# Two-layer attention and mixture kernel: split products with float16 halves instead of rounded 32-bit halves

**Profile.** How to read it: one execution, slowest core, us unless ns; L and a number is a source line. 1 busy time by engine, 2 the same in 40 slices (tenths; PEclk the granted TensorE clock), 3 DMA queues, 4 the chain that set the end, 5 groups by cost and what they waited for, 6 DMA issues and landing times.

```text
span 1724.3 us, 27901 instructions
## 1 busy us (share of the span) xinstructions
PE 1685.7 (98%) x10527; PEld 1154.8 (67%) x10527; DVE 1026.2 (60%) x2137; ACT 950.5 (55%) x1261; POOL 306.2 (18%) x402
## 2 busy tenths in 40 slices
PE   6999999999999999999999999999999999999998
PEld 2222222222227888888888989889898888888887
DVE  7532233343338756765557778767997876575554
ACT  6999999999995222422245444544444432242222
POOL 2112212212200000000015345534443100000000
PEclk9999999999999999999999999999999999999999
DMA  4010100000210020000000000000000200300000
GB/s 135 15 25 14 25 16 17 19 20 14 72 46 1 1 98 1 1 0 1 0 1 1 1 1 2 1 1 1 2 1 26 74 1 13 112 12 13 13 13 25
DMA packets 33697, 35.91 MB, mean 21 GB/s; under 512 B 3271, under 2 KB 30494, under 8 KB 33566
## 3 DMA queue, kind: packets, MB, share of 16 engines
q1 hardware_dynamic: 33566, 34.14, 6.6%
HBM read 22.07 MB, written 4.19 MB: 15 GB/s over the span
## 4 chain that ended last, share of the span: by engine, by line
PE 79%; ACT 10%; issue 7%; DVE 2%; DMA 0%; POOL 0%; ACTq 0%; SPq 0%; DVEq 0%
ACT a_probs L620 9%; PE a_out L394 7%; PE f_h L861 7%; PE f_ypsum L863 7%; PE f_ypsum L861 7%; PE f_ypsum L862 7%; PE f_h L863 7%; PE f_h L862 7%; PE a_scores L742 4%; PE d_outs L861 4%; PE d_outs L862 4%; PE d_outs L863 4%; PE d_banks L861 3%; PE d_banks L863 3%; PE d_banks L862 3%
## 5 line engine op out<-in xcount | busy, mean ns | idle before, releaser
L620 ACT ACTIVATE a_probs<-a_scores 128x1024 f32<-128x1024 f32 x544 | 500.0, 1214 | 6.8 <-PE a_scores L742 6.6
L1212 ACT ACTIVATE f_gelu<-f_h,f_bcol 128x512 f32<-128x512 f32 x256 | 176.5, 690 | 464.9 <-PE f_h L863 452.4
L394 PE MATMUL a_out<-a_probs,a_values 128*32 128x512 f32 (+3 forms) x2560 | 293.6, 540 | 6.5 <-ACT a_probs L620 5.5
L1272 DVE TENSOR_SCALAR f_hh<-f_gelu,f_gates 128x512 fp32r<-128x512 f32 x256 | 124.9, 488 | 236.6 <-ACT f_gelu L1212 235.3
L1709 ACT ACTIVATE d_score<-d_dist,d_nksq 128x512 f32<-128x512 f32 x128 | 92.8, 725 | 217.3 <-DVE d_dist L1852 215.4
L1274 DVE SCALAR_TENSOR_TENSOR f_hl<-f_gelu,f_gates,f_hh 128x512 fp32r<-128x512 f32 x256 | 192.3, 751 | 9.2
L742 PE MATMUL a_scores<-a_moving,a_fixed 64*128 64x512 f16 (+3 forms) x1280 | 183.6, 353 | 10.0 <-ACT a_probs L620 4.0
L1746 POOL TENSOR_TENSOR distance_raw<-distance_raw,d_p 128x512 f32<-128x512 f32 x112 | 147.0, 1313 | 191.4 <-ACT d_p L1684 191.3
L634 POOL TENSOR_SCALAR_AFFINE_SELECT a_probs<-a_probs 128x256 f32<-128x256 f32 (+1 forms) x224 | 97.8, 451 | 419.9 <-ACT a_probs L620 417.9
L742 PEld LDWEIGHTS a_scores<-a_moving,a_fixed 64*128 64x128 f16 x1280 | 48.9, 94 | 175.2 <-ACT a_probs L620 121.1
L861 PE MATMUL f_h<-c_xhi,f_w 128*128 128x512 f32 x384 | 155.2, 404 | 1.0 <-DVE f_w L932 1.0
(11 more groups left out here) (238 smaller groups left out, 2977.3 us busy)
## 6 DMA issues: line engine op xcount, KB each, us to landing
f_raw<-in_L_ffn_W SPq DMA_DIRECT2D x24, 512.0 KB, 7.7
a_fixed<-a_moving SPq DMA_DIRECT2D x60, 96.0 KB, 2.3
x<-in_L_attn_a_x SPq DMA_DIRECT2D x7, 512.0 KB, 6.0
out<-x SPq DMA_DIRECT2D x7, 512.0 KB, 2.9
f_raw<-in_L_ffn_W SPq DMA_DIRECT2D x12, 256.0 KB, 4.0
a_fixed<-a_moving SPq DMA_DIRECT2D x60, 32.0 KB, 2.0
f_early_raw<-in_L_ffn_W SPq DMA_DIRECT2D x4, 256.0 KB, 3.4
x<-in_L_attn_a_x SPq DMA_DIRECT2D x2, 256.0 KB, 3.0
```

Source lines behind the costliest of these rows:

```text
L394: mm = pe.matmul(spare[32 * j:32 * j + 32, i % 2, skip:skip + w], values[:, G % 2, kt + tile, j, :], probs[:, u % UR, j % 2, col:col + w], ...
L620: act.activation(probs[:, u % UR], scores[:, 2 * (u % SR):2 * (u % SR) + 2, :], ACT.Exp, scale=HD ** -0.5)\
L1212: act.activation(gel[:, n % HR, :], hps[:, n % 2, :], ACT.Gelu, bias=mix.bcol[:, q, FT * e + j:FT * e + j + 1])\
L1272: dve.tensor_scalar(hh[:, n % HR, :], gel[:, n % HR, :], gate, None, ALU.mult).then_inc(s_hh, 1)
```

**Old kernel.**

| | kernel before |
|---|---|
| profiled execution, time / span | 1726.31 us / 1724.3 us |
| TensorE matmul busy | 1685.7 us (98%) |
| TensorE weight load busy | 1154.8 us (67%) |
| VectorE / ScalarE / GpSimd busy | 1026.2 (60%) / 950.5 (55%) / 306.2 us (18%) |
| exponentials of head attention (L620) | x544, 500.0 us |
| mixture matmuls, 512 columns, all tiles | six forms of x384 and twelve of x64, 3072 in all, 389 to 404 ns each |
| value products of distance attention, 256 columns | three forms of x512, 283 ns each |
| score products of distance attention, 512 columns | three forms of x256, 393 to 410 ns each |
| projections of distance attention | six forms of x32 (512 columns), three of x60 (256 columns) |
| weight load of such a half / of a float16 128 x 128 tile | 188 ns / 99 ns |
| VectorE, 128x512 from SBUF: convert / subtract | 0.42 us / 0.69 us (one of each at 515 us) |
| read from HBM | 22.07 MB |
| granted TensorE clock | 0.999 |

**Reference program.**

```python
x = x + attn_a(layernorm(x))   # 16 heads of 16, causal softmax, q = k = v = input
x = x + ffn(layernorm(x))
x = x + attn_b(layernorm(x))   # q, k, v = x @ W + b (256 x 256); scores = exp(-dist_sq(q, k));
                               # out = softmax(scores) @ v @ Wo + bo, over all 2048 keys
x = x + ffn(layernorm(x))

def ffn(x):                    # 8 experts, W1 256 x 1024, W2 1024 x 256
    pooled = x.mean(axis=1)    # one choice of 2 experts for each batch entry
    top_scores, top_idx = top_k(pooled @ Wr, 2)
    weights = softmax(top_scores)
    h = gelu(einsum('btd,bkdf->bktf', x, W1[top_idx]) + b1[top_idx])
    y = einsum('bktf,bkfd->bktd', h, W2[top_idx]) + b2[top_idx]
    return einsum('bk,bktd->btd', weights, y)
```

**Change tried.** The halves become float16: the normalised columns, the weights, the gated hidden values, queries, keys, values and probabilities. So that they stay in range, operands are multiplied by powers of two and the results multiplied back. For the weights these come from the inputs: during head attention all eight experts are loaded, two at a time, and VectorE takes their largest absolute value; in the last group two transposes, a short chain of small VectorE operations and one matmul turn the maxima into factors on all partitions. The load of the chosen experts' weights follows the last scan. The number, shape and order of the split products stay.

```diff
+    W1, W2, Q, V, H = range(5)
+    COLUMNS = 1024.0
+    DISTANCE_COLUMNS = 8.0
+    PROBS = 4096.0
+    VALUES = 2.0 ** -11
...
+    def load_expert(self, sp, e, mix):
+        if e >= 2:
+            sp.wait_ge(self.s_scan, 2 * (e - 1))
+        sp.dma_start(mix.raw1[:, e % 2], self.pr.W1[e].rearrange("(k p) f -> p k f", p=P)).then_inc(self.s_arrived[e % 2], 16)
+        sp.dma_start(mix.raw2[:, e % 2], self.pr.W2[e].rearrange("(j p) d -> p j d", p=P)).then_inc(self.s_arrived[e % 2], 16)
...
+    def largest(self, dve, out, of):
+        return dve.tensor_reduce(out=out, in_=of, axis=AX.X, op=ALU.max, apply_absolute_value=True)
+
+    def scan(self, dve, e, mix):
+        dve.wait_ge(self.s_arrived[e % 2], 32 * (e // 2 + 1))
+        for i, raw in enumerate((mix.raw1, mix.raw2)):
+            self.largest(dve, self.by_expert[:, i, e:e + 1], raw[:, e % 2].rearrange("p a n -> p (a n)")).then_inc(self.s_scan, 1)
...
+    def clear(self, dve):
+        dve.memset(self.tops[:], 0.0).then_inc(self.s_found, 1)
+
+    def gather(self, dve):
+        w, tops = self.inputs, self.tops
+        dve.wait_ge(self.s_found, 1)
+        dve.wait_ge(self.s_scan, 2 * E)
+        dve.wait_ge(self.pr.s_dw, 4 * 16)
+        dve.wait_ge(self.pr.s_db, 5 * 16)
+        flat = w.all[:].rearrange("p i k n -> p i (k n)")
+        for i in range(2):
+            self.largest(dve, tops[:, i:i + 1], self.by_expert[:, i, :]).then_inc(self.s_found, 1)
+        self.largest(dve, tops[:, 2:3], w.all[:, 2:4].rearrange("p i k n -> p (i k n)")).then_inc(self.s_found, 1)
+        for i in range(2):
+            self.largest(dve, tops[:, 3 + i:4 + i], flat[:, i, :]).then_inc(self.s_found, 1)
+        self.largest(dve, tops[:, 5:6], self.b1[:]).then_inc(self.s_found, 1)
+        self.largest(dve, tops[0:2 * KD, 6:7], w.bias_rows[0:2 * KD, :]).then_inc(self.s_found, 1)
+
+    def turn(self, pe, bank):
+        pe.wait_ge(self.s_found, 8)
+        pe.transpose(bank[0:8, 0:P], self.tops[:], self.pr.ident[:]).then_inc(self.s_turned, 1)
...
+    def read(self, dve, bank):
+        dve.wait_ge(self.s_turned, 1)
+        dve.tensor_reduce(out=self.top[:], in_=bank[0:8, 0:P], axis=AX.X, op=ALU.max).then_inc(self.s_found, 1)
...
+    def choose(self, dve, bank):
+        row, bound, exponent, pair = self.row, self.bound, self.exponent, self.pair
+        dve.wait_ge(self.s_turned, 2)
+        dve.tensor_copy(row[:], bank[0:1, 0:8]).then_inc(self.s_found, 1)
+        dve.wait_ge(self.s_found, 10)
+        dve.tensor_copy(bound[0:1, 0:2], row[0:1, 0:2]).then_inc(self.s_found, 1)
...
+        dve.tensor_scalar(bound[:], bound[:], 2.0 ** -40, None, ALU.max).then_inc(self.s_found, 1)
+        dve.wait_ge(self.s_found, 15)
...
+        dve.tensor_scalar(pair[0:1, 0:5].bitcast(I32), exponent[:], -bits, 268.0 * bits, ALU.mult, ALU.add).then_inc(self.s_found, 1)
+        dve.tensor_scalar(pair[0:1, 5:10].bitcast(I32), exponent[:], bits, -14.0 * bits, ALU.mult, ALU.add).then_inc(self.s_found, 1)
+
+    def spread(self, pe, bank):
+        pe.wait_ge(self.s_found, 18)
+        pe.matmul(bank[:, 0:10], self.pr.ones[0:1, :], self.pair[0:1, :], start=True, stop=True).then_inc(self.s_turned, 1)
...
+    def finish(self, dve, bank):
+        dve.wait_ge(self.s_turned, 3)
...
+        SCAN_LOAD = {9: (0, 1), 13: (2,), 15: (3, 4), 17: (5,), 19: (6, 7)}
+        SCAN_AT = {9: 0, 10: 1, 11: 2, 13: 3, 14: 4, 15: 5, 17: 6, 21: 7}
...
+                for e in SCAN_LOAD.get(job, ()):
+                    scales.load_expert(sp, e, mix)
...
+            sp.wait_ge(scales.s_scan, 2 * E)
...
+                if i in SCAN_AT and c < 3:
+                    scales.scan(dve, SCAN_AT[i], mix)
...
-                if i == LAST:
-                    weights.halves(dve, "q", 0)
-                    weights.halves(dve, "k", 1)
+                if i in SCAN_AT and c == 3:
+                    scales.scan(dve, SCAN_AT[i], mix)
+                if i == LAST - 1:
+                    scales.clear(dve)
+                    scales.gather(dve)
                 if i == LAST + 1:
+                    scales.read(dve, spare[:, 0, :])
+                    scales.choose(dve, spare[:, 0, :])
                     weights.read_biases(dve, spare[:, 0, :])
+                    scales.finish(dve, spare[:, 0, :])
                 if i == LAST + 2:
+                    weights.scale_biases(dve)
+                    weights.halves(dve, "q", 0, scales.query_weights)
+                    weights.halves(dve, "k", 1, scales.query_weights)
                     weights.read_values(dve, spare[:, 1, :])
                     weights.read_product(dve, spare[:, 1, :])
-                    weights.halves(dve, "vo", 2)
+                    weights.halves(dve, "vo", 2, scales.of(scales.V))
...
-                if at == 9:
+                if at == 8:
+                    free(0)
+                    scales.turn(pe, spare[:, 0, :])
+                    reads[0].append((scales.s_found, 9))
+                elif at == 9:
+                    free(0)
+                    scales.turn_row(pe, spare[:, 0, :])
+                    reads[0].append((scales.s_found, 10))
+                elif at == 10:
                     free(0)
                     weights.turn_biases(pe, spare[:, 0, :])
                     reads[0].append((weights.s_bias_b, 1))
+                elif at == 11:
+                    free(0)
+                    scales.spread(pe, spare[:, 0, :])
+                    reads[0].append((scales.s_found, scales.READ))
                 elif at == 15:
                     free(1)
                     weights.turn_values(pe, spare[:, 1, :])
...
-        self.hi = sb("c_xhi", [P, KD, self.RING * 2 * P], F32R)
-        self.lo = sb("c_xlo", [P, KD, self.RING * 2 * P], F32R)
+        self.hi = sb("c_xhi", [P, KD, self.RING * 2 * P], F16)
+        self.lo = sb("c_xlo", [P, KD, self.RING * 2 * P], F16)
...
+    def scale(self, u):
+
+        return Scales.DISTANCE_COLUMNS if u // (NB * TILES // 2) == 1 else Scales.COLUMNS
...
-        act.activation(self.hi[:, :, self.at(u)], bank.rearrange("p (k n) -> p k n", k=KD), ACT.Copy).then_inc(self.s_hi, 1)
+        act.activation(self.hi[:, :, self.at(u)], bank.rearrange("p (k n) -> p k n", k=KD), ACT.Copy, scale=self.scale(u))\
+           .then_inc(self.s_hi, 1)
...
-        dve.tensor_tensor(self.lo[:, :, self.at(u)], bank.rearrange("p (k n) -> p k n", k=KD), self.hi[:, :, self.at(u)].bitcast(F32),
-                          ALU.subtract).then_inc(self.s_lo, 1)
+        dve.scalar_tensor_tensor(out=self.lo[:, :, self.at(u)], in0=bank.rearrange("p (k n) -> p k n", k=KD), scalar=self.scale(u),
+                                 in1=self.hi[:, :, self.at(u)], op0=ALU.mult, op1=ALU.subtract).then_inc(self.s_lo, 1)
...
-        act.activation(self.parts[i][:, 0], self.raw(q, i), ACT.Copy).then_inc(self.s_wh, 1)
+        act.activation(self.parts[i][:, 0], self.raw(q, i), ACT.Identity, scale=self.weight_scale(i)).then_inc(self.s_wh, 1)
...
-        dve.tensor_tensor(lo, self.raw(q, i), hi.bitcast(F32), ALU.subtract).then_inc(self.s_wl, 1)
+        dve.scalar_tensor_tensor(out=lo, in0=self.raw(q, i), scalar=self.weight_scale(i), in1=hi, op0=ALU.mult, op1=ALU.subtract)\
+           .then_inc(self.s_wl, 1)
...
+        dve.tensor_scalar(self.gate_scaled[:, q, :], bank[:, 0:TOPK], scales.of(scales.H), None, ALU.mult).then_inc(self.s_gates, 1)
...
-        hh = sb(f"{st}_hh", [P, HR, CHUNK], F32R)
-        hl = sb(f"{st}_hl", [P, HR, CHUNK], F32R)
+        hh = sb(f"{st}_hh", [P, HR, CHUNK], F16)
+        hl = sb(f"{st}_hl", [P, HR, CHUNK], F16)
...
-                act.activation(gel[:, n % HR, :], hps[:, n % 2, :], ACT.Gelu, bias=mix.bcol[:, q, FT * e + j:FT * e + j + 1])\
+                act.activation(gel[:, n % HR, :], hps[:, n % 2, :], ACT.Gelu, bias=mix.bcol[:, q, FT * e + j:FT * e + j + 1],
+                               scale=pr.scales.hidden)\
...
-                    dve.tensor_scalar(ysb[:, k, :], yps[:, KD * (chunk % 2) + k, :], mix.b2w[:, q, 1, k:k + 1], None, ALU.add)\
+                    dve.tensor_scalar(ysb[:, k, :], yps[:, KD * (chunk % 2) + k, :], pr.scales.result, mix.b2w[:, q, 1, k:k + 1],
+                                      ALU.mult, ALU.add)\
...
-        khi = sb("d_khi", [P, KD, S], F32R)
-        klo = sb("d_klo", [P, KD, S], F32R)
-        vhi = sb("d_vhi", [P, TILES, D], F32R)
-        vlo = sb("d_vlo", [P, TILES, D], F32R)
...
-        phi = sb("d_phi", [P, HR, CHUNK], F32R)
-        plo = sb("d_plo", [P, HR, CHUNK], F32R)
+        phi = sb("d_phi", [P, HR, CHUNK], F16)
+        plo = sb("d_plo", [P, HR, CHUNK], F16)
...
-                dve.tensor_copy(phi[:, n % HR, :], p32[:, n % R, :]).then_inc(s_phi, 1)
+                dve.tensor_scalar(phi[:, n % HR, :], p32[:, n % R, :], Scales.PROBS, None, ALU.mult).then_inc(s_phi, 1)
                 dve.wait_ge(s_phi, n + 1)
```

(114 more changed lines are left out.)

52 lines of the change are left out of this document (32 added, 20 removed).

**After the run.** Change in run time: -3.7%.

The kernel after takes 1663.7 us (median of 4 runs, 1663.65 to 1665.57) against 1728.17 us before; the ratio is 0.9632, 95% interval 0.9615 to 0.9649. The span of the profiled execution fell from 1724.3 to 1661.9 us, by 62.4 us. The runs of the kernel before lie near 1726.4 or near 1728.2 us, so a difference of 2 us to it says nothing.

A forecast was written before the change was run, and what follows sets the result against it. TensorE was taken to bound the kernel from about 520 us on, ScalarE head attention before it. 1728 us less 54 for closer products plus 12 of allowances gave 1686 us, range 1664 to 1718 in 8 of 10 cases.

The forecast's parts named there:

- From 520 us on, TensorE bounds the kernel: Mixtures and distance attention: from about 520 us to the end, TensorE's split products follow each other without a gap.
- 5 to 10 ns of each product is not columns: Split products: float16 halves remove this excess, saving about 31 us in the mixtures and 23 us in distance attention.
- The excess was tied to the 188 ns weight load: Split products: the excess belongs to the 32-bit halves, whose weight load lasts 188 ns against 99.
- 4 us of new waits in distance attention: Distance attention: VectorE's scaled high half costs about 0.1 us more, its share nears 0.82; 4 us allowed.
- 8 us in head attention: Head attention: sixteen scans mostly in VectorE's idle time, 16.8 MB of loads and the chain of factors; 8 us allowed.
- The other side, about 1742 us: Whole kernel: float16 products keep 227 ns, only scans, factors and heavier VectorE work remain; slower was given 0.10.
- The two allowances (12 us): Added costs: 4 us of new waits in distance attention and 8 us in head attention.

**Why the prediction was right, and where its terms were off.**

The main cause of the measured outcome: matmuls with 16-bit operands follow each other more closely. A split product of 512 columns is followed by the next one after 215.9 ns, where with 32-bit rounded halves it was 227.6 ns in the mixtures and 230.6 ns in distance attention; with 256 columns it is 109.2 ns for 120.0. TensorE bounds these stages, so the sum lands on the time: 3072 x 11.7 ns = 36 us, 960 x 14.7 ns = 14 us and 1728 x 10.8 ns = 19 us, together 69 us, of which 62.4 us are seen in the span. The kernel before with only the type of the halves changed took 1663.71 us, as the whole change did (1663.7), and the kernel after with only the type changed back took 1740.1 us. Why 32-bit operands stand wider stays open.

Closer matmuls with 16-bit halves were what the prediction rested on, with a forecast of 1686 us and a range from 1664 to 1718. The measured time, 1663.7 us, lies on the lower end of that range, as written 0.3 us under it: the gain, 64.5 us, is half again the 42 us forecast, and a little more would have put it clearly outside. Point by point:

- **From 520 us on, TensorE bounds the kernel.** Right: after the change it is busy 97% of the span, and all but 0.4 us of the gain lies in the three later stages.
- **5 to 10 ns of each product is not columns, and goes with the 32-bit halves; starts would be 217 and 109 ns apart.** Right in kind, but the term was too small. It took the 227 ns of a mixture for distance attention too, where the spacing was 230.6 ns; it took 117 ns for 256 columns from three neighbours, where the mean of more than 1600 is 120.0; and it expected 217 ns after the change, where it became 215.9. It counted 1716 products of 256 columns; the trace has 1728. So 69 us were to be had, not 54: 36 for 31 in the mixtures, 33 for 23 in distance attention. A mean over a stage would have shown it; two rows did not. The Trainium skill's page "TensorE: Matmul & The Clock Gate", under "Back-to-back issue gap", puts the gap of an isolated matmul of N columns at N/2.4 + 2.5 ns, by which it would be 216 ns for 512 columns and 109 for 256, and a stream of weight loads and matmuls of 512 columns at about 131 ns each. The measured stream, weight loads and all, stands at 215.9 and 109.2 ns: the first figure fits here and the second does not.
- **The excess was tied to the 188 ns weight load.** This link failed. In the kernel before with 64 of 128 weight columns loaded for most products, in 134 ns instead of 188, the 512-column products stood 229.6 to 230.0 ns apart and the time was 1728.54 us. Only at 256 columns did the shorter load give something, 3.4 of 10.8 ns.
- **4 us of new waits in distance attention, because VectorE's operations get heavier.** Some came, but not for that reason. VectorE's share rose from 77% to 82% of the stage, and TensorE's idle time from 2.3 to 8.6 us. The stage's products should have saved 33 us and it became 25.8 us shorter, so 7 us were given back. VectorE's scaled high half did get longer, from 479 to 564 ns, near the 0.1 us forecast, but its work in the stage stayed at 356 us. With float16 halves and no scaled operation the stage has the same idle time. What is left is that the stage became shorter and VectorE's work in it did not; that this is the cause is argued, not shown. The rows, of the kernel before, the kernel after and the kernel with float16 halves alone (the first number after the length is TensorE's busy time, the third VectorE's):

```profile
887.00:1347.00 460.00, 457.67 (x2882) 409.96 (x2881) 355.61 (x651) 219.26 (x359) 201.09 (x163) 1.00 0.01 3
```

```profile
869.00:1303.00 434.00, 425.40 (x2883) 282.64 (x2882) 356.85 (x653) 229.28 (x359) 200.10 (x163) 1.00 0.01 4
```

```profile
869.00:1303.00 434.00, 425.32 (x2881) 282.26 (x2879) 357.73 (x651) 217.39 (x359) 199.12 (x163) 1.00 0.01 4
```

The longest waits that ended on VectorE's work in the kernel after, with their total, count and longest (before, such waits came to 0.7 us on the low half of the probabilities, 0.9 us on that of the columns and none on the distances):

```profile
PE d_banks L1038 <- DVE d_dist L2052: 3.0, 7, 0.8
PE d_outs L1038 <- DVE d_plo L2001: 1.7, 2, 1.0
...
PE d_turns L1038 <- DVE c_xlo L1032: 1.2, 1, 1.2
```

- **8 us in head attention for the scans of the experts' weights, their loads and the chain of factors.** Wrong: nothing. The stage ended at 518.9 us, before at 519.3, without loads and scans at 519.0, and with only the type of the halves changed at 519.2. Sixteen operations of 2.28 us and 16.8 MB are large, but ScalarE's exponentials set the end and nothing that they wait for was late. Idle time that is well spread should have been priced at zero.
- **The other side, about 1742 us: the products keep their distance and only the added work remains.** (1728 and the 12 us of allowances make 1740.) The kernel after with 32-bit halves took 1740.1 us, near that number for another reason. Unused tiles of the same sizes in the kernel before, with no work added, give 1739.47 us: the placement of the 32-bit halves in SBUF costs the 13 us, not the added work.

The two allowances (12 us) and the underestimated spacing (15 us) both pushed the forecast up, against 7 us that were truly given back: 20 us too high in all, by the spans (22 us by the medians).

**What to carry to other kernels.**

Where TensorE runs gapless, read what a matmul costs as the mean distance between starts over a whole stage, not from a few rows, and compare it between operand types: with 32-bit rounded operands a product of this kernel took 11.7 to 14.7 ns more at 512 columns and 10.8 ns more at 256 than with 16-bit ones. Work put on an engine that is idle between steps of a stage bound elsewhere is free until a wait of the bounding engine ends on it (36 us of scans on VectorE cost nothing beside ScalarE's exponentials). And a run that takes one part of a change back moves the tiles behind it: with 32-bit operands a difference of under 1% may be placement, which a run with unused tiles of the same sizes settles.

**What the runs showed of the hardware that was not expected.**

- **32-bit halves are sensitive to where they lie.** A shift by about half a kilobyte moved the mean distance in the mixtures from 227.6 to 231.1 and 232.2 ns, and the kernel from 1726.63 to 1739.47 us. Two kernels with the same placement and different work agree to 0.1 ns. The columns and the projection weights did not move in this run, so the effect comes from tiles behind them; which ones, and why the place matters, stays open. The granted clock was 0.998 to 1.000 throughout.
- **A shorter weight load is not a closer matmul.** A load of 64 columns took 134 ns with 32-bit halves (188 for 128), and the 512-column products came no closer (229.6 ns for 227.6 in the mixtures, 230.0 for 230.6 in distance attention). With 16-bit halves it took 110 ns, more than the 98 ns of 128 columns. The Trainium skill's page "TensorE: Matmul & The Clock Gate", under "Weight-path perf modes", says that the fast weight load is on when the number of weights is 128 and the type is not FP32; both durations agree with that.
- **With 16-bit weights a change of width costs.** Between a 64-column and a 128-column product the distance was 0.31 to 0.32 us instead of 0.22, either way round, and mixing widths throughout took the kernel from 1663.7 to 1853.7 us in one run. That this is the change between fast and plain weight load is argued from the rule just cited, not shown.
- **A factor read from a tile costs ScalarE about 90 ns.** The Gelu took 778 ns with its scale from a tile, one value for each partition, 687 to 690 ns with a constant; the exponential of the distance 814 for 722 to 725 ns. ScalarE was busy 988.1 us in the kernel after for 950.5 before, and with constant factors the kernel took the same time (1663.71 us), so the difference is off the path. The Trainium skill's page "ScalarE: Activation LUTs", under "What ACT_TABLE_LOAD costs", gives about 93 ns for each such pointer operand; the trace agrees, with 88 to 92 ns.
